# Message phase: a second, 16-bit one-hot for the transpose, and records loaded as two tiles

**Trace summary.** The page is one execution under the profiler, slowest core; times in us unless marked ns, Lnnn a source line. Parts: engine busy times, 40 slices in busy tenths (PEclk is TensorE's granted clock), DMA queues, the critical chain, the costliest instruction groups (busy, mean ns, idle before and its releaser), DMA issues. The chain is left out here.

```text
span 3050.7 us, 52563 instructions
## 1 busy us (share of the span) xinstructions
PE 1943.8 (64%) x10366; PEld 1549.5 (51%) x10367; DVE 1656.6 (54%) x5472; ACT 993.0 (33%) x3238; POOL 1918.8 (63%) x2007
## 2 busy tenths in 40 slices
PE   0240000009999999999356999993356667666687
PEld 0110000008877877866255999993235555555455
DVE  8486000017777777756531222223668888888556
ACT  0110000005555555533120333331234444444442
POOL 0588777767766666567517777754647777777320
PEclk9985555559999999999755999996679988998899
DMA  5332222224444444520143111112234444446100
GB/s 221 93 77 40 55 49 55 55 54 130 127 116 117 117 116 116 126 98 1 62 173 91 35 35 39 35 38 57 64 88 105 105 105 106 104 105 126 21 14 29
DMA packets 340608, 251.76 MB, mean 83 GB/s; under 512 B 257227, under 2 KB 296323, under 8 KB 338098
## 3 DMA queue, kind: packets, MB, share of 16 engines
q0 software_dynamic: 82816, 146.48, 18.7%
q1 hardware_dynamic: 248628, 96.90, 12.5%
q10 hardware_dynamic: 9086, 7.53, 0.8%
HBM read 189.45 MB, written 60.54 MB: 82 GB/s over the span
## 5 line engine op out<-in xcount | busy, mean ns | idle before, releaser
L1915 POOL DMA_INDIRECT scratch_recs<-sb_rec,sb_ss_pos x416 | 433.3, 1042 | 220.4 <-issue 128.8
L1368 POOL DMA_INDIRECT sb_a_got<-scratch_table,sb_a_rec x464 | 448.6, 967 | 176.2 <-issue 113.3
L548 POOL DMA_INDIRECT sb_m_got<-scratch_b_table,sb_m_rec x440 | 417.8, 950 | 201.2 <-DVE sb_m_msg L575 96.5
L1487 PE MATMUL ps_a_po<-sb_a_got,sb_a_probT 128*125 128x258 f32 x928 | 294.8, 446 | 169.1 <-issue 128.3
L620 PE MATMUL ps_m_pt<-sb_ident,sb_m_attr 128*128 128x128 f32 x220 | 60.7, 276 | 439.4 <-DVE sb_m_oh L567 439.4
L366 POOL DMA_INDIRECT scratch_recs<-sb_sd_rec,sb_sd_pos x272 | 271.2, 997 | 95.4 <-issue 81.6
L1487 PEld LDWEIGHTS ps_a_po<-sb_a_got,sb_a_probT 128*125 128x125 f32 x928 | 180.0, 216 | 221.4 <-issue 173.3
L638 PE MATMUL ps_m_seg<-sb_m_msg,sb_m_oh 128*125 128x257 f32 x880 | 263.8, 381 | 17.9 <-issue 17.6
L628 PE MATMUL ps_m_pre<-sb_w1c,sb_m_attrT 128*128 128x256 f32 x880 | 262.6, 380 | 0.3 <-ACT sb_m_ohT L600 0.3
L620 PEld LDWEIGHTS ps_m_pt<-sb_ident,sb_m_attr 128*128 128x128 f32 x220 | 31.0, 141 | 442.3 <-DVE sb_m_oh L567 439.6
L575 DVE TENSOR_TENSOR sb_m_msg<-ps_m_pre,sb_m_got 128x256 f32<-128x256 f32 x440 | 186.8, 425 | 100.2 <-PE ps_m_pre L630 96.7
(11 more groups left out here) (330 smaller groups left out, 4610.7 us busy)
## 6 DMA issues: line engine op xcount, KB each, us to landing
scratch_recs<-sb_fs_blank SPq DMA_DIRECT2D x11, 1320.0 KB, 17.9
sb_m_rec<-scratch_recs SPq DMA_DIRECT2D x220, 66.0 KB
sb_rec<-in_edge_attr SPq DMA_DIRECT2D x26, 512.0 KB, 4.8
sb_w1s<-in_L_ffn_W SPq DMA_DIRECT2D x8, 1024.0 KB, 12.8
sb_w2s<-in_L_ffn_W SPq DMA_DIRECT2D x8, 1024.0 KB, 11.4
sb_a_got<-scratch_table,sb_a_rec POOLq DMA_INDIRECT x464
scratch_tokens<-sb_t_blank SPq DMA_DIRECT2D x7, 1024.0 KB
sb_e_tok<-scratch_tokens SPq DMA_DIRECT2D x56, 128.0 KB, 2.0
```

What stands on the lines that cost most here:

```text
L548: nc.gpsimd.indirect_dma_start(out=got[b][:, :], out_offset=None, in_=b_table, in_offset=bass.IndirectOffsetOnAxis(ap=rec[b // 2][:, b % 2 ...
L1368: nc.gpsimd.indirect_dma_start(out=got[b][:, h, :], out_offset=None, in_=table, in_offset=bass.IndirectOffsetOnAxis(ap=rec[b][:, h, 1:2].b ...
L1487: last = nc.tensor.matmul(p_o[b % 2][:, 0:HC], probT[b % 4][:, h * T:(h + 1) * T], got[b][:, h, :], start=(h == 0), stop=(h == 1))
L1915: nc.gpsimd.indirect_dma_start(out=recs, out_offset=bass.IndirectOffsetOnAxis(ap=pos[b][:, g:g + 1].bitcast(U32), axis=0), in_=rec[b][:, g ...
```

**Timings so far.**

| what | value |
|---|---|
| median of 3 runs | 3058.9 us (3055.92 to 3060.06) |
| the profiled execution | 3052.9 us, span 3050.7 us |
| TensorE busy over the span | 1943.8 us (64%) |
| VectorE busy over the span | 1656.6 us (54%) |
| ScalarE busy over the span | 993.0 us (33%) |
| GpSimd busy over the span | 1918.8 us (63%) |

**Reference program.**

```python
row, col = (edge_indices[0], edge_indices[1])
edge_in = jnp.concatenate([h[row], h[col], edge_attr], axis=-1)
msg = jax.nn.relu(edge_in @ W1.T + b1) @ W2.T + b2
agg = jax.ops.segment_sum(msg, row, num_segments=h.shape[0])
```

**Modification.** VectorE compares twice per block. The first comparison writes a 16-bit one-hot, `thin` (four buffers), which TensorE transposes with the 16-bit identity into a 16-bit PSUM tile. The second writes the single-precision one-hot for the segment sum, as before. The record is loaded by two transfers, attributes and the two tail words (8 bytes of each record), into tiles of their own; so TensorE transposes the attributes from where the transfer put them, and ScalarE's packing copy is gone.

```diff
 
     with phase(nc, shared) as a:
         w = a.sb("w1c", [2 * EA, 2, D])
-        rec = [a.sb(f"m_rec{b}", [B, 2, REC]) for b in range(U // 2)]
+        attr = [a.sb(f"m_attr{b}", [B, 2, EA]) for b in range(U // 2)]
+        tail = [a.sb(f"m_tail{b}", [B, 2, 2]) for b in range(U // 2)]
         got = [a.sb(f"m_got{b}", [B, D]) for b in range(U)]
         oh = [a.sb(f"m_oh{b}", [B, T]) for b in range(U)]
-        attr = [a.sb(f"m_attr{b}", [B, 2, EA]) for b in range(2)]
+        thin = [a.sb(f"m_thin{b}", [B, T], BF16) for b in range(4)]
         attrT = [a.sb(f"m_attrT{b}", [2 * EA, B]) for b in range(2)]
         ohT = [a.sb(f"m_ohT{b}", [T, B], BF16) for b in range(4)]
         msg = [a.sb(f"m_msg{b}", [B, D + 1]) for b in range(4)]
         p_t = [a.ps(f"m_pt{b}", [B, 512]) for b in range(2)]
-        p_oh = [a.ps(f"m_poh{b}", [T, 512]) for b in range(2)]
+        p_oh = [a.ps(f"m_poh{b}", [T, 1024], BF16) for b in range(2)]
         p_pre = [a.ps(f"m_pre{b}", [B, 512]) for b in range(2)]
         p_seg = [a.ps(f"m_seg{b}", [T, 512]) for b in range(2)]
         w_in, w_zero = a.sem("m_w_in"), a.sem("m_w_zero")
         rec_in = [a.sem(f"m_rec_in{b}") for b in range(U // 2)]
         got_in = m.indirect_sems(U)
-        packed = a.sem("m_packed")
+        thinned = a.sem("m_thinned")
         marked, turned, copied, pre, added, relued, summed, taken, cleared = (
             a.sem("m_" + s) for s in ("marked", "turned", "copied", "pre", "added", "relued", "summed", "taken", "cleared"))
         block = a.block()
@@ -534,20 +535,24 @@
                     sp.sem_inc(m.tick, 1)
                 after(sp, turned, q + 1 - U + 1)
                 sp.sem_inc(m.tick, 1)
-                sp.dma_start(rec[b][:, :, :], recs[bass.ds(q * B, 2 * B), :].rearrange("(h p) c -> p h c", h=2)
-                             ).then_inc(rec_in[b], 16)
+                after(sp, marked, q + 1 - U + 1)
+                sp.sem_inc(m.tick, 1)
+                two = recs[bass.ds(q * B, 2 * B), :].rearrange("(h p) c -> p h c", h=2)
+                with nc.allow_non_contiguous_dma(reason="two words of each record"):
+                    sp.dma_start(tail[b][:, :, :], two[:, :, EA:REC]).then_inc(rec_in[b], 16)
+                sp.dma_start(attr[b][:, :, :], two[:, :, 0:EA]).then_inc(rec_in[b], 16)
             pipelined(sp, EB // 2, [(0, load)], U // 2)
 
         @block.gpsimd
         def _(pool):
             def gather(k, b):
                 q = U * k + b
-                pool.wait_ge(rec_in[b // 2], 16 * (k + 1))
+                pool.wait_ge(rec_in[b // 2], 32 * (k + 1))
                 after(pool, added, q - U + 1)
                 pool.sem_inc(m.tick, 1)
                 nc.gpsimd.indirect_dma_start(
                     out=got[b][:, :], out_offset=None, in_=b_table,
-                    in_offset=bass.IndirectOffsetOnAxis(ap=rec[b // 2][:, b % 2, EA + 1:EA + 2].bitcast(U32), axis=0)
+                    in_offset=bass.IndirectOffsetOnAxis(ap=tail[b // 2][:, b % 2, 1:2].bitcast(U32), axis=0)
                 ).then_inc(got_in[b], 16)
             pipelined(pool, EB, [(0, gather)], U)
 
@@ -562,9 +567,12 @@
 
             def mark(k, b):
                 q = U * k + b
-                dve.wait_ge(rec_in[b // 2], 16 * (k + 1))
+                dve.wait_ge(rec_in[b // 2], 32 * (k + 1))
+                after(dve, turned, q - 3)
+                nc.vector.tensor_scalar(thin[b % 4][:, :], m.ramp[:, 0:T], tail[b // 2][:, b % 2, 0:1], None,
+                                        ALU.is_equal).then_inc(thinned, 1)
                 after(dve, summed, q - U + 1)
-                nc.vector.tensor_scalar(oh[b][:, :], m.ramp[:, 0:T], rec[b // 2][:, b % 2, EA:EA + 1], None,
+                nc.vector.tensor_scalar(oh[b][:, :], m.ramp[:, 0:T], tail[b // 2][:, b % 2, 0:1], None,
                                         ALU.is_equal).then_inc(marked, 1)
 
             def add(k, b):
@@ -584,12 +592,6 @@
 
         @block.scalar
         def _(act):
-            def pack(k, b):
-                q = U * k + b
-                if b % 2 == 0:
-                    act.wait_ge(rec_in[b // 2], 16 * (k + 1))
-                    after(act, turned, q - 3)
-                    nc.scalar.copy(attr[b // 2 % 2][:, :, :], rec[b // 2][:, :, 0:EA]).then_inc(packed, 1)
 
             def copy(k, b):
                 q = U * k + b
@@ -603,7 +605,7 @@
                 q = U * k + b
                 act.wait_ge(added, q + 1)
                 nc.scalar.activation(msg[b % 4][:, 0:D], msg[b % 4][:, 0:D], ACT.Relu).then_inc(relued, 1)
-            pipelined(act, EB, [(5, relu), (2, copy), (0, pack)], U)
+            pipelined(act, EB, [(5, relu), (2, copy)], U)
 
         @block.tensor
         def _(pe):
@@ -613,13 +615,13 @@
 
             def turn(k, b):
                 q = U * k + b
-                pe.wait_ge(marked, q + 1)
+                pe.wait_ge(thinned, q + 1)
                 after(pe, copied, q - 1)
                 if b % 2 == 0:
-                    pe.wait_ge(packed, (U // 2) * k + b // 2 + 1)
-                    nc.tensor.transpose(p_t[b // 2 % 2][:, 0:B], attr[b // 2 % 2][:, :, :].rearrange("p h a -> p (h a)"),
+                    pe.wait_ge(rec_in[b // 2], 32 * (k + 1))
+                    nc.tensor.transpose(p_t[b // 2 % 2][:, 0:B], attr[b // 2][:, :, :].rearrange("p h a -> p (h a)"),
                                         m.ident[:, :])
-                nc.tensor.transpose(p_oh[b % 2][:, 0:B], oh[b][:, :], m.ident[:, :]).then_inc(turned, 1)
+                nc.tensor.transpose(p_oh[b % 2][:, 0:B], thin[b % 4][:, :], m.ident_b[:, :]).then_inc(turned, 1)
 
             def sum_up(k, b, t):
                 q = U * k + b
```

**Outcome.** The changed kernel takes 3054.28 us (median of 20 runs, 3049.43 to 3058.54), the kernel before 3060.68 us in the same series (3055.92 to 3064.77). The medians differ by 6.4 us (0.21%); by the ratio it is 0.19% or 5.8 us, with an interval of 3.7 to 8.0 us. The two profiled executions have spans of 3050.8 and 3050.7 us, so what the change does has to be read from the stage, not from the whole. All executions told of here lie within 0.2% of their kernel's median but one: of the ten of the kernel before with reordered transposes (the last experiment), one fell in a slow state and took 5518.1 us, and it is left out of the ratio.

The account below looks back on a forecast made before the run. The prediction took TensorE to bound the message phase, at 1.41 us per block. Its sum was 3058.9 us, less 2 for the shorter transpose, plus about 1 for a start waiting for two transfers: 3058 us, range 3036 to 3070.

Parts of the forecast that it names:

- no change: Whole kernel: time within 0.2% of before, chance 0.50; faster by over 0.2% had 0.24, slower 0.26.
- the main mechanism: Message phase, TensorE: segment sum's f32 weight load, 0.105 us from the transpose's start, leaves little of a possible 24 us.
- Removing the copies of ScalarE buys nothing: Message phase, ScalarE: its 220 packing copies are off the path, so removing them saves nothing.
- The residue of the transpose: Message phase, TensorE: segment sum can start 0.105 us after the transpose, against 0.11; about 2 us saved over 440 blocks.
- VectorE has room: Message phase, VectorE: a second comparison of 0.19 us on 1.03 gives 1.22 us per block, below TensorE's 1.41.
- The way to the slower side: Loop turns, 22: VectorE catches up later, delaying by two comparisons, 0.4 us each; 3068 us; slower by over 0.2%: 0.26.
- The second transfer per pair: Message phase, record loads: transfers run about twenty blocks ahead, with the DMA engines busy 0.44.
- The 1 us put down for the start: Start: waiting for two transfers adds about 1 us.

**Why the prediction was right, and where a step of it missed.**

The prediction was 3058 us with a range of 3036 to 3070 and "no change" as the likeliest outcome. The kernel took 3054.3 us against 3060.7 (ratio 0.9981 [0.9974, 0.9988]), a gain of 0.19%. By that ratio it lies just inside the band of no change (0.2%); the medians alone, 0.21% apart, lie just outside, and the interval reaches beyond the band. The sum of the prediction had 1 us less than its 3058.9 us for the kernel before, and about 6 were measured, so the main mechanism was right, but that the gain stayed at the edge of the band is in part luck.

**The main cause of the outcome is that a shorter instruction on TensorE exposed the weight load behind it.** The 16-bit transpose of the one-hot holds TensorE for 0.055 us, not 0.11, which over 440 blocks could have given 24 us. But the segment sum next in line needs an f32 weight load of about 0.105 us that starts only with the transpose, and so the products behind came as late as before: 0.54 us from transpose to the next block's attribute product against 0.55, and 1.363 us per block in both. The run that shows it moved the transposes ahead of the last 16-bit product and changed nothing else, so that a 16-bit load stands behind the short transpose: a block then took 1.315 us, the message phase 15.9 us less, and by the ratios to before (0.9923 [0.9907, 0.9940] and 0.9981) the kernel ran 17.8 us faster than the changed one. The same move in the kernel before, whose f32 transpose is as long as the load, gave nothing (ratio 1.0008 [0.9998, 1.0018], 1.368 us per block). So in that order the 16-bit transpose saves 0.053 us per block, and in the order of the changed kernel none. The Trainium skill, "TensorE: Matmul & The Clock Gate", section "LDWEIGHTS (loading the stationary operand)", puts a weight load at its columns divided by 1.2, in ns. For 128 columns this is an estimate of 107 ns. The trace agrees: in the changed kernel, at full clock, 0.54 us from transpose to attribute product less the 0.44 us that the segment sum takes in the kernel before (1002.51 to 1002.95) leave 0.10 us for the load; and 128x128 f32 loads with nothing to hide them took 0.21 us each at half the clock.

**Removing the copies of ScalarE buys nothing: right for ScalarE, and incomplete.** The prediction judged the copy by the engine that made it. What its removal changed was the wait on TensorE: one semaphore compared with ten values per turn of the loop became ten semaphores compared with one value, and nine register instructions left TensorE's queue. TensorE's idle time at the 21 turns of the loop fell from 17.6 to 15.5 us. In the changed kernel, a satisfied wait with ten values put it back at 17.5 us; in the kernel before, ten semaphores in place of one took it to 15.4 us, with the packing copy in place. This is the step that failed, and it is worth 2.3 us (616.4 against 618.7 us for the phase).

**The residue of the transpose, 0.005 us x 440 = 2 us: near in size, wrong in place.** In steady state nothing is saved. The shorter transpose pays at the turn of the loop, where the branch comes 0.05 us sooner after it: 0.06 us per turn, about 1.2 us. With the 16-bit comparison and transpose alone put into the kernel before, it took 3056.2 us (0.9992 [0.9983, 1.0002]) and its phase 617.5 us.

**VectorE has room: right.** Its second comparison takes 0.19 us where VectorE doesn't wait (1014.79 to 1014.98). Its busy time went from 73 to 82 us of 100, or by 0.12 us per block, where the prediction added 0.19. The way to the slower side that was named, VectorE catching up late at each of the 22 turns, did not come about: with the comparison and the 16-bit transpose alone 20 blocks took 28.29 us, not more than the 28.35 of before.

**The second transfer per pair: no cost in the loop.** The DMA engines' share rose from 0.44 to 0.48. The 1 us put down for the start does not show either: from the first load to the first transpose it is 8.6 us before and 8.5 us after.

**What stays open.** The stage explains 3.3 us of the measured 5.8 to 6.4, just less than the lower edge of the interval (3.7 to 8.0 us). The rest stays open, and the traces don't locate it: behind the message phase, where the code is the same, the changed kernel's profiled execution was 3.7 us slower, not faster, and over eight profiled executions that part took 1746.9 to 1758.6 us. The whole time is a blunt tool at this size. Of the kernels with a part of the change put in or taken out, three whose phase gained 1.2 to 2.2 us came out at 3055.8, 3056.2 and 3056.4 us, and one whose phase gained 2.3 us at 3060.4 us, against 3059.3 us for the kernel before in that series.

**What to carry to other kernels.**

A matmul or transpose made shorter on TensorE pays only as far as the weight load behind it still fits under it: look at what starts together with it on the weight-load row, and put a short one ahead of an instruction with a quick load. Such a move has a price of its own: with the f32 transpose in place it made the phase 3.9 us longer. A wait on one counting semaphore took a register instruction for each new value in this unrolled loop; one semaphore per buffer needs one value per turn. Here it mattered only at the turn of the loop, where TensorE's queue is held up by the branch and the load of registers and the engine runs out of work; that shows as idle time put down to "issue".

**What the runs showed of the hardware.**

- Nine register instructions less in a loop of 20 blocks took 0.10 to 0.12 us off each turn of the loop, and nothing off the blocks between (1.363 us in all kernels with the old order). From the branch to the next segment sum it is 2.27 to 2.28 us in all eight kernels, of which the load of registers has a record of 1.61 to 1.62 us; TensorE is idle for 0.77 to 0.97 us at the turn. Only the time until the branch changes, by 0.11 us with the register instructions (0.30 to 0.19 us after the transpose, and 0.25 to 0.13 us with the 16-bit one). That is the distance from one register instruction to the next there (0.11 us), so it fits the one right ahead of the branch; leaving out that one alone was not tried.
- The weight load of the transposed one-hot (16-bit, 128 columns) fits under a matmul that holds TensorE for 0.06 us (1002.02 to 1002.08 in the kernel with the transposes moved ahead of the last 16-bit product), and its record lasts 0.10 us; the load of the 125-column 16-bit one-hot has a record of 0.14 us (median 137 ns). The Trainium skill, "TensorE: Matmul & The Clock Gate", section "Weight-path perf modes — Fast Weight Load (FWL) and DoubleRow", says that a quicker load is on for 128 weights of a type that isn't FP32. The records of 96 and 137 ns agree with that; a run with 128 columns in both was not made. The two lines are of the changed kernel and of the one with the transposes moved:

```profile
L624 PEld LDWEIGHTS ps_m_poh<-sb_ident_b,sb_m_thin x440: 135/137/286, 678.3 to 1295.8; 128*125 128x125 bf16 x147
```

```profile
L636 PEld LDWEIGHTS ps_m_pre<-sb_a,sb_m_ohT x440: 95/96/152, 680.6 to 1281.6; 125*128 125x128 bf16 x147
```

- In the changed kernel the record of the segment sum starts 0.06 us after the transpose and its weight load (before, 0.11 us) and lasts 0.65 us, not 0.59, while the product behind comes as late as before. That fits a record that starts before the weights are all in: what it starts sooner is added to its length. A start time alone would have told of a gain of 0.05 us per block that isn't there.
